# A two-step graph network: the next one-hot built ahead of split and join, the root's table first in the prologue, the tail tiles' P half stored first

## The diff under test

On VectorE the one-hot for the next iteration's first fetch is issued after `add_gathered`, ahead of `split_tiles` and `join_rows`, in the last quarter (u = 3) of each iteration; it was issued behind both. In the prologue `msgT` is cleared by VectorE ahead of its first statistics, not by ScalarE; ScalarE's first operation is a square root on a dummy tile. The loads of `w2` and `be2` move from ScalarE's queue to SyncE's. The turn of `w2` and the fold of `w2` into `w1` leave the projection's pipeline and run once the tables are staged, in the first iteration. `set_degrees` is issued after four of the seven first copies of parts. TensorE no longer waits for `fetch_ids` ahead of the first iteration, but in it. GpSimd makes `node_ids` ahead of its normalizations and sets the bias row of ones after them. In the tail of step 0 the two tiles' P halves are computed into one bank, added and stored, and then the Q halves in another bank.

```diff
@@ GpSimd
-            nc.gpsimd.memset(lhs[WINDOW + CE:K_PRE, :, :], 1.0).then_inc(bias_ready, 1)
-            pool.wait_ge(bias_ready, 1)
+            nc.gpsimd.iota(node_ids[:, :, :], ...).then_inc(ids_ready, 1)
             for b, (t0, n) in enumerate(BATCHES):
...
-            nc.gpsimd.iota(node_ids[:, :, :], ...).then_inc(ids_ready, 1)
+            pool.wait_ge(pool_norm_done, sum(dve_share(n) < n for _, n in BATCHES))
+            nc.gpsimd.memset(lhs[WINDOW + CE:K_PRE, :, :], 1.0).then_inc(bias_ready, 1)
+            pool.wait_ge(bias_ready, 1)
@@ ScalarE, prologue
-            act.dma_start(w2[:, :], we2).then_inc(w2_in, 16)
-            act.dma_start(be2_col[:, :], be2.rearrange("o c -> c o")).then_inc(w2_in, 16)
             act.wait_ge(consts_ready, 1)
-            clear_messages(msgT[:, :])
+            nc.scalar.activation(root_warm[:, :], eps[:, :], ACT.Sqrt)
             root(0, *BATCHES[0])
...
-                if b == TURN_AT:
-                    act.wait_ge(w2_turned, 1)
-                    nc.scalar.activation(w2T[:, :], bank[6][:, 0:C], ACT.Copy).then_inc(w2T_ready, 1)
-                if b == FOLD_AT:
-                    act.wait_ge(folded, 1)
-                    nc.scalar.activation(w21[:, :], bank[6][:, 2 * C:4 * C], ACT.Copy).then_inc(fold_ready, 1)
-                    nc.scalar.activation(be21[:, :], bank[6][0:1, 0:2 * C], ACT.Copy).then_inc(fold_ready, 1)
@@ ScalarE, send_tiles
-                act.wait_ge(tile_staged, s * TURNS + t + 1)
+                if n > 1 and s < STEPS - 1:
+                    act.wait_ge(tail_p_staged, s + 1)
+                else:
+                    act.wait_ge(tile_staged, s * TURNS + t + 1)
...
                     act.dma_start(p_tab[s + 1][rows, :]...).then_inc(p_stored[s + 1], 16)
-                    act.dma_start(q_tab[s + 1][rows, :]...).then_inc(q_stored[s + 1], 16)
                     if split:
                         nc.scalar.activation(p_parts[s + 1][:, bass.ds(t, n), 0, :], tile[:, 0:n, 0, :], ACT.Copy
                                              ).then_inc(first_parts, 1)
+                    if n > 1:
+                        act.wait_ge(tile_staged, s * TURNS + t + 1)
+                    act.dma_start(q_tab[s + 1][rows, :]...).then_inc(q_stored[s + 1], 16)
@@ ScalarE, ahead of the loop
                 act.wait_ge(p_staged, len(BATCHES))
-                for t0, n in BATCHES:
+                copy_turned()
+                for t0, n in BATCHES[:4]:
                     part_first(t0, n)
                 set_degrees()
+                for t0, n in BATCHES[4:]:
+                    part_first(t0, n)
+                copy_folded()
@@ TensorE, update_tiles
+                if n > 1 and s < STEPS - 1:
+                    for k, into, done in ((0, bank[6], tail_p_prod), (1, bank[7], tile_prod)):
+                        for j in range(n):
+                            nodes = slice((t + j) * P, (t + j + 1) * P)
+                            o = into[:, j * C:(j + 1) * C]
+                            nc.tensor.matmul(o, msgT[:, nodes], w21[:, k * C:(k + 1) * C], start=True, stop=False)
+                            last = nc.tensor.matmul(o, deg_one[0:1, nodes], be21[:, k * C:(k + 1) * C], start=False, stop=True)
+                        last.then_inc(done, 1)
+                    return
@@ TensorE, ahead of the loop and in its first iteration
-            pe.wait_ge(fold_ready, 3)
             pe.wait_ge(weights_in, 16 * W_DMAS)
+            turn_w2()
...
-                pe.wait_ge(fetch_ids_ready, 1)
+                fold_w2()
...
+                        if first and s == 0:
+                            pe.wait_ge(fetch_ids_ready, 1)
                         spread_ids(i + 1)
@@ VectorE, prologue and finish_tiles
+            nc.vector.memset(msgT[:, :], 0.0).then_inc(msg_zero, 1)
             tile_stats(0, *BATCHES[0])
...
+                if s < STEPS - 1 and n > 1:
+                    for k, made, source, done in ((0, (tail_p_prod, s + 1), bank[6], tail_p_staged),
+                                                  (1, (tile_prod, s * TURNS + t + 1), bank[7], tile_staged)):
+                        dve.wait_ge(*made)
+                        nc.vector.tensor_tensor(tile[:, 0:n, k, :], source[:, 0:n * C].rearrange("p (t c) -> p t c", t=n),
+                                                base_tab[:, bass.ds(t, n), k, :], ALU.add).then_inc(done, 1)
+                    return
@@ VectorE, windowed_iteration
                         add_gathered(s, seq, it, (u - 1) % U, opening)
+                    if u == U - 1 and not (last and s == STEPS - 1):
+                        build_src_onehot(s, i + 1, 0)
+                    if u == U - 1 and tile and not first_tile and s < STEPS - 1:
+                        split_tiles(s, i - LAG - 1)
                     if u in PE_GROUPS and not opening:
                         join_rows(s, i, PE_GROUPS.index(u))
-                    if u == U - 1 and tile and not first_tile and s < STEPS - 1:
-                        split_tiles(s, i - LAG - 1)
-                    if u == U - 1 and not (last and s == STEPS - 1):
-                        build_src_onehot(s, i + 1, 0)
```

More of the change, by code:

```diff
@@ L40 @@
 TURNS = LOOP_TILES + 1
-TURN_AT = 2
-FOLD_AT = 4
 assert len(BATCHES) == 7 and GROUPS % U == 0 and NP % 8 == 0 and CHUNK <= 512 and TAIL_TILES == 2 and N + WINDOW <= NP
@@ L68, in gnn_kernel @@
         eps = sb("eps", [P, 1])
+        root_warm = sb("root_warm", [P, 1])
         window_ids = sb("window_ids", [P, WINDOW])
@@ L130, in gnn_kernel @@
         weights_in = sem("weights_in")
-        w2_in = sem("w2_in")
         tables_in = sem("tables_in")
@@ L195, in gnn_kernel @@
         tile_prod = sem("tile_prod")
+        tail_p_prod = sem("tail_p_prod")
+        tail_p_staged = sem("tail_p_staged")
         tile_staged = sem("tile_staged")
@@ L202, in gnn_kernel @@
         TABLE_DMAS = [len(BATCHES)] + [TURNS] * (STEPS - 1)
-        W_DMAS, T_DMAS = 2 + 2 * U, 2
+        W_DMAS, T_DMAS = 4 + 2 * U, 2
         block = ctx.enter_context(nc.Block())
@@ L236, in _ @@
             sp.dma_start(fetch_src[:, :], src_row).then_inc(fetch_in, 16)
+            sp.dma_start(w2[:, :], we2).then_inc(weights_in, 16)
+            sp.dma_start(be2_col[:, :], be2.rearrange("o c -> c o")).then_inc(weights_in, 16)
             sp.dma_start(tail_rows[0:1, :], be2).then_inc(weights_in, 16)
@@ L318, in _ @@
             pool.wait_ge(ids_ready, 1)
-            nc.gpsimd.memset(lhs[WINDOW + CE:K_PRE, :, :], 1.0).then_inc(bias_ready, 1)
-            pool.wait_ge(bias_ready, 1)
+            nc.gpsimd.iota(node_ids[:, :, :], pattern=[[P, NODE_TILES], [0, P]], base=ID_BASE, channel_multiplier=1,
+                           allow_small_or_imprecise_dtypes=True).then_inc(ids_ready, 1)
             for b, (t0, n) in enumerate(BATCHES):
@@ L328, in _ @@
                     last.then_inc(pool_norm_done, 1)
-            nc.gpsimd.iota(node_ids[:, :, :], pattern=[[P, NODE_TILES], [0, P]], base=ID_BASE, channel_multiplier=1,
-                           allow_small_or_imprecise_dtypes=True).then_inc(ids_ready, 1)
+            pool.wait_ge(pool_norm_done, sum(dve_share(n) < n for _, n in BATCHES))
+            nc.gpsimd.memset(lhs[WINDOW + CE:K_PRE, :, :], 1.0).then_inc(bias_ready, 1)
+            pool.wait_ge(bias_ready, 1)
             def windowed_group(s, i, u, first):
@@ L383, in part_first @@
                                      ).then_inc(first_parts, 1)
-            def clear_messages(m):
-                nc.scalar.activation(m, iota_part[:, :].to_broadcast([P, NP]), ACT.Copy, scale=0.0).then_inc(msg_zero, 1)
             def root(b, t0, n):
@@ L423, in _, with copy_turned, copy_folded @@
             nc.scalar.activation(window_ids_ps, window_ids[:, :], ACT.Copy).then_inc(ids_placed, 1)
-            act.wait_ge(weights_in, 16 * W_DMAS)
-            nc.scalar.activation(tail_rows[0:1, :], tail_rows[0:1, :], ACT.Copy, scale=2.0).then_inc(fold_ready, 1)
+            def copy_turned():
+                act.wait_ge(w2_turned, 1)
+                nc.scalar.activation(w2T[:, :], bank[6][:, 0:C], ACT.Copy).then_inc(w2T_ready, 1)
+                act.wait_ge(weights_in, 16 * W_DMAS)
+                nc.scalar.activation(tail_rows[0:1, :], tail_rows[0:1, :], ACT.Copy, scale=2.0).then_inc(fold_ready, 1)
+            def copy_folded():
+                act.wait_ge(folded, 1)
+                nc.scalar.activation(w21[:, :], bank[6][:, 2 * C:4 * C], ACT.Copy).then_inc(fold_ready, 1)
+                nc.scalar.activation(be21[:, :], bank[6][0:1, 0:2 * C], ACT.Copy).then_inc(fold_ready, 1)
             def set_degrees():
@@ L463, in send_tiles @@
                                   ).then_inc(p_stored[s + 1], 16)
-                    act.dma_start(q_tab[s + 1][rows, :].rearrange("(t p) c -> p t c", t=n), tile[:, 0:n, 1, :]
-                                  ).then_inc(q_stored[s + 1], 16)
                     if split:
@@ L468, in send_tiles @@
```

(12 more changed lines are left out.)

## The computation

```python
h = jnp.maximum(_layernorm(x, axis=-1), 0.0)
x0 = x
for _ in range(2):                                   # MESSAGE_STEPS
    edge_input = jnp.concatenate([h[src], h[dst], edge_attr_32], axis=-1)
    m_ij = jax.nn.relu(edge_input @ We1 + be1) @ We2 + be2
    h = h + jax.ops.segment_sum(m_ij, dst, num_segments=N)
return x0 + h + bias
```

## Where the time went without the edit

| | before |
|---|---|
| time, median of 3 | 1009.57 us |
| profiled execution, its own time | 1009.95 us |
| span of its profile | 1008.0 us |
| PE busy | 916.1 us (91%) |
| POOL busy | 705.8 us (70%) |
| DVE busy | 568.5 us (56%) |
| ACT busy | 437.7 us (43%) |
| granted TensorE clock, mean | 0.967 |
| idle time of PE before the first half's fetches that DVE's `src_onehot` ended | 31.9 us |
| chain that ended last | PE 45%, DMA 28%, DVE 8%, issue 7%, POOL 7% |

### Profiler output for the unedited kernel

The page is one execution under the profiler, slowest core; times in us unless marked ns, Lnnn a source line. Parts: engine busy times, 40 slices in busy tenths (PEclk is TensorE's granted clock), DMA queues, the critical chain, the costliest instruction groups (busy, mean ns, idle before and its releaser), DMA issues.

```text
span 1008.0 us, 25699 instructions
## 1 busy us (share of the span) xinstructions
PE 916.1 (91%) x6730; PEld 708.4 (70%) x6730; DVE 568.5 (56%) x1279; ACT 437.7 (43%) x786; POOL 705.8 (70%) x755
## 2 busy tenths in 40 slices
PE   4399999999999999999997999999999999999997
PEld 4377767767767767767774677777777777777775
DVE  6366556556556556556553554656565555556553
ACT  5544434435435435435432344444444454444432
POOL 6677776776776776776733777777777777777773
PEclk9779999999999999999997998999999999999998
DMA  5534444434434434434422444444444444444431
GB/s 161 149 96 109 114 105 106 109 101 105 109 101 104 108 102 105 107 102 103 108 73 55 110 107 105 111 110 113 107 110 109 111 109 106 112 110 112 109 106 49
DMA packets 118485, 106.76 MB, mean 106 GB/s; under 512 B 53655, under 2 KB 86813, under 8 KB 118461
## 3 DMA queue, kind: packets, MB, share of 16 engines
q1 hardware_dynamic: 82204, 52.68, 20.0%
q0 software_dynamic: 23360, 47.89, 19.6%
q10 hardware_dynamic: 12896, 5.90, 2.0%
HBM read 98.18 MB, written 8.19 MB: 106 GB/s over the span
## 4 chain that ended last, share of the span: by engine, by line
PE 45%; DMA 28%; DVE 8%; issue 7%; POOL 7%; ACT 2%; DVEq 1%; SPq 0%; POOLq 0%; ACTq 0%
PE bank L598 23%; DMA gath<-p_tab,src_idx 20%; PE bank L588 8%; PE bank L618 7%; DMA src_idx<-src_groups 7%; POOL gath L338 6%; DVE src_onehot L817 2%; PE bank L624 2%; PE bank L641 2%; PE bank L642 2%; DVE gath L824 1%; DVE act_in L847 1%; DVE rest L798 1%; PE bank L534 1%; DVE p_parts L800 1%
## 5 line engine op out<-in xcount | busy, mean ns | idle before, releaser
L338 POOL DMA_INDIRECT gath<-p_tab,src_idx x730 | 689.6, 945 | 282.1 <-issue 192.9
L598 PE MATMUL bank<-p_parts,src_onehot 128*128 128x384 bf16 x1275 | 230.1, 332 | 35.5 <-DVE src_onehot L817 31.9
L447 ACT ACTIVATE act_in<-act_in 128x512 f32<-128x512 f32 x208 | 129.9, 625 | 284.1 <-DVE act_in L847 276.9
L588 PEld LDWEIGHTS bank<-rhs,lhs 97*128 97x128 f32 x1664 | 217.4, 195 | 30.8 <-ACT fetch_ids L499 11.0
L588 PE MATMUL bank<-rhs,lhs 97*128 97x128 f32 x1664 | 224.0, 278 | 16.4 <-ACT fetch_ids L499 10.8
L847 DVE TENSOR_TENSOR act_in<-bank,gath 128x512 f32<-128x512 f32 x208 | 142.4, 685 | 157.6 <-DMA gath<-p_tab,src_idx 113.3
L598 PE MATMUL bank<-p_parts,hT 128*128 128x384 bf16 x1275 | 229.5, 331 | 0.5 <-DVE gath L824 0.4
L618 PE MATMUL bank<-onehot,act_in 128*128 128x64 f32 x1664 | 210.7, 270 | 5.2 <-issue 4.0
L618 PEld LDWEIGHTS bank<-onehot,act_in 128*128 128x128 f32 x1664 | 204.3, 193 | 5.6 <-issue 5.6
L598 PEld LDWEIGHTS bank<-p_parts,src_onehot 128*128 128x128 bf16 x1275 | 120.7, 100 | 116.8 <-issue 41.6
L440 ACT ACTIVATE lhs<-dst_rows,window_neg 64x512 f32<-64x512 int32 x208 | 147.2, 708 | 68.4 <-DVE tile_out L890 64.3
(11 more groups left out here) (87 smaller groups left out, 305.9 us busy)
## 6 DMA issues: line engine op xcount, KB each, us to landing
dst_rows<-dst_row SPq DMA_DIRECT2D x208, 128.0 KB
lhs<-edge_t SPq DMA_DIRECT2D x208, 64.0 KB
gath<-p_tab,src_idx POOLq DMA_INDIRECT x730
rhs<-q_tab SPq DMA_DIRECT2D x208, 32.0 KB
src_idx<-src_groups SPq DMA_DIRECT2D x208, 2.0 KB
p_tab<-base_tab SPq DMA_DIRECT2D x6, 256.0 KB, 2.2
q_tab<-base_tab SPq DMA_DIRECT2D x6, 256.0 KB, 2.2
p_tab<-tile_out ACTq DMA_DIRECT2D x23, 64.0 KB
```

What stands on the lines that cost most here:

```text
L338: nc.gpsimd.indirect_dma_start(gath[:, u, j, :], None, p_tab[s], bass.IndirectOffsetOnAxis(ap=src_idx[:, u, j:j + 1], axis=0)).then_inc(ga ...
L447: nc.scalar.activation(act_in[:, u, :, :], act_in[:, u, :, :], ACT.Relu).then_inc(relu_done, 1)
L588: last = nc.tensor.matmul(bank[PRE_BANK[u]][:, j * C:(j + 1) * C], lhs[:, u, j * P:(j + 1) * P], rhs[:, u, :], start=True, stop=True)
L598: last = nc.tensor.matmul(fetched, src_onehots[u // SPREAD][:, t, :], p_parts[s][:, t, :, :].rearrange("p k c -> p (k c)"), start=(t == 0) ...
```

## A guess before measuring

TensorE was taken to pace step 0, with GpSimd's gathers the next limit and the pace of step 1. Loop 22, prologue 4.5 and step's end 2 us sum to 28.5 us, so 981 us; range 975 to 989 us.

## Timing with the edit

The edit saved 3.3% of the run time.

| | before | after |
|---|---|---|
| time, median | 1009.40 us (4 runs) | 976.33 us (4 runs, 973.91 to 977.0) |
| ratio to before, 95% interval | | 0.9668 [0.9651, 0.9685] |
| profiled execution, its span | 1009.95, 1008.0 us | 976.25, 974.3 us |
| PE busy; span less PE busy | 916.1; 91.9 us | 916.2; 58.1 us |
| first gather of step 0 starts | 30.59 us | 25.69 us |

The kernel became 3.3% faster. TensorE does the same work in the same busy time; what went is 33.8 us of its idle time, and the span fell by 33.7 us. The table cuts that sum, with one event of every iteration as a ruler (the transpose of the next ids, at the start of the last quarter): 5.60 us lie before iteration 0's, 0.67 us in iterations 1 to 4, 25.07 us in iterations 5 to 25, 2.34 us between the last one and the first gather of step 1, and nothing behind it.

A forecast was written before the change was run, and what follows sets the result against it.

The forecast's parts named there:

- The direction and the place: Step 0: TensorE sets the pace; its whole 1.12 us wait for the one-hot goes, making the iteration 17.74 us.
- the loop's term: Step 0's loop: 1.0 us less in each of the 22 iterations that hold a split, 22 us in all.
- The prologue's term: Prologue: msgT clearing, a table load and the fold leave the path; gathers start 4 to 5 us earlier, counted 4.5 us.
- The step's end: End of step 0: the first gather of step 1 and TensorE's fetch come earlier, counted as 2 us.
- the tail's own term: Step 0's tail: P ready after half of 4.67 us, first gather 2.5 us earlier, TensorE's fetch gaining 1.4 us.
- Nothing from the order in the second step: Step 1: no split there and gathers set the pace, so the new order gains nothing.
- The strongest way to a slower time: Split ahead of join holds rows and bank: 0.3 us lost in each of 48 iterations, 1017 us; slower 0.02.

## Afterwards

### Why the prediction was right, and where its terms were off

The main cause of the measured outcome: in the first message step TensorE stood for 1.12 us in every iteration, because VectorE built the next iteration's one-hot only behind the join and the three dependent operations of the split. With the one-hot ahead of them an iteration takes 17.68 us instead of 18.87 us in the mean, 25.1 us over the 21 iterations concerned. With only that order put back the kernel took 1003.4 us against 976.3 us; with only that order changed, the kernel before took 984.0 us against 1009.4 us.

- **The direction and the place** were right. The prediction said that TensorE paces the first step, that the whole wait goes, and that split and join end before TensorE is free. They end 1.27 us ahead of the next fetch, and that fetch no longer waits.
- **The size of the loop's term** was short. The prediction took 1.0 us off each of 22 iterations, 22 us, though its own reading gave 1.12, as a margin for GpSimd's gathers: 14 of them take 17.4 us. The margin wasn't needed. The iterations from the fifth on run at 17.67 to 17.68 us; the gain is 1.18 us in most and 1.19 us in the mean, as two of them had taken 18.93 and 19.02 us before. The wait gives 1.12 us of it; the rest is that the fetch, where it has no wait, starts 0.07 us before the matmuls ahead of it end. Over the 21 intervals concerned that makes 25.1 us. The 22nd iteration that holds a split, the last, gains in another place, in the step's end.
- **The prologue's term** was short, and here a step failed. The prediction had both starts right, VectorE's first message one-hot near 37.5 us and gathers 4 to 5 us earlier, but took the gathers as what the first step hangs on, and sized the term by them, 4.5 us. VectorE started at 37.46 us, 5.57 us earlier, the gathers 4.90 us earlier, and iteration 0, by the transpose of its ids on TensorE, was 5.60 us earlier. With the degrees set behind all seven copies again, VectorE's start and iteration 0 both came 1.19 us later and the first gather didn't move. So VectorE's start sets it. The 5.60 us are good to about a microsecond: three more kernels with the new prologue reached iteration 0 at 50.44 to 51.40 us, against 50.39 us. How the other 4.4 us divide among the removed table load, the clearing on another engine and the fold out of the pipeline was not run apart. In the trace, the first square root's result is read on VectorE at 6.12 us, where it was 9.83 us: 3.7 us of it are there.
- **A further 0.67 us** in iterations 1 to 4 was in no term. Nearly all of it lies in iteration 1, where TensorE passes from 1.2 to 2.4 GHz. Over the seven kernels it varied by up to 1.1 us (that iteration took 18.83 us before and 18.21 us after the change, and 17.72 us in a kernel with the changed prologue and VectorE's old order), nearly as much as its twelve matmuls of the first fetch did, so I put it down to where the clock rises and not to the change: this part of the gain is luck.
- **The step's end** was sized at 2 us and gave 2.3 us in the trace, but that is 1.9 us by the tail and 0.4 us ahead of it. With the tail alone put back the first gather came 2.0 us later behind the last message sum. The 0.4 us are what is left of more: in the kernel before, TensorE waited 0.83 us in the last iteration for a sum of messages that stood behind the one-hot on VectorE; that wait is gone, and with only the old order put back it returned. An idle stretch behind it is 0.3 us shorter, and eight matmuls at a slower clock took 0.7 us of it back. No term had any of this. The parts of the tail's own term were less good. The prediction let the P half be ready after half of 4.67 us; it took 2.96 us, as each narrow pair of matmuls takes 0.72 us where a wide one takes 1.15 us. So the gather gained 1.9 us and not 2.5 us, and TensorE's first fetch gained 0.3 us and not 1.4 us. That made no difference to the total, as the second step is as long as before from its first gather on: 466.3 us in both. That they agree so closely is partly chance, as the seven kernels spread from 465.8 to 467.3 us there.
- **Nothing from the order in the second step**: right. There gathers, loads of their indices and the issue between them make most of the chain that ended last, and the mean iteration is 17.5 us before and 17.4 us after. With the old order put back alone, the second step took 466.0 us from its first gather against 466.3 us.
- **The strongest way to a slower time**, a join held up by the split, did not occur: the split, ahead of the join, is through at 423.3 us, when the fetched rows are ready too, and the join ends 1.27 us before the bank is needed.

In all, 5.6 + 0.7 + 25.1 + 2.3 us give the 33.7 us by which the span fell; 28.5 us were forecast. 976.33 us is inside the range of 975 to 989 us, near its lower end: of the 5.2 us between the forecast gain and that of the spans, 3.1 us lie in the loop's term, 1.1 us in the prologue sized by the wrong start, and 1.0 us in iterations 1 to 4 and the step's end.

On the table load the trace and a page of the Trainium skill can be set side by side: "ScalarE: Activation LUTs", section "What ACT_TABLE_LOAD costs", has 1283 ns for the load and 1380 ns of drain beside it for each switch. The trace has the load at 1.28 us, as the page does, but no drain around it, and the measurement decides: in the kernel before, the clearing of `msgT` ended at 8.19 us, the load began at 8.20 us, and the root started at 9.50 us, 0.02 us behind its end. So the second load stood for 1.3 us of this path, and not for 2.66 us.

### What to carry to other kernels

When a busy engine waits a little in every iteration for an operation of an engine that idles, look at what the idle engine does just before that operation: here it was moved ahead of four operations that could wait, into the 3.9 us for which VectorE idled ahead of the join, at no cost. Such a wait came back in full here although the next limit lay only 0.25 us below the new pace (14 gathers in 17.43 us, against 17.68 us), with no other wait on the waiting engine in the stage; an allowance of 0.12 us an iteration for that limit was not needed. And where two starts move by different amounts, find which one the next stage hangs on before either is put into the sum.

### What the runs showed of the hardware

- TensorE's clock is at one of two levels, 0.50 (1.2 GHz) and 1.00 (2.4 GHz) of the granted clock, and at the start of the loop it rises at different points of the same work in different kernels. In the kernel after, TensorE had worked without a wait from 51.21 us on, at 0.50 up to 57 us and at 1.00 from 58 us on. The twelve matmuls of the first fetch took 2.99 us at a mean granted clock of 0.70 with the order put back, 3.47 us (0.59) in the kernel after, 4.02 us (0.50) with the degrees set last, and 2.12 us in the loop at 1.00. That is about a microsecond of scatter between kernels in a stretch that their edits leave as it was. The Trainium skill, "TensorE: Matmul & The Clock Gate", Part 1, has these two levels and a rise with activity; the traces agree.
- In the tail of the first step, behind 1.9 us of idle TensorE after the change and 2.2 us before it, the last eight message matmuls took 1.94 us at 0.50 in the kernel after, and 1.21 us at a mean granted clock of 0.83 in the kernel before. The narrow and wide matmuls behind them ran at 0.50 in both.
- On VectorE three loads of window bases in a row, behind its loop, hold it up for 1.6 us. Each takes its sequencer 0.6 us: 0.30 us of load, 0.19 us of register work, and the rest between them. It costs the kernel nothing as long as VectorE is ahead, and 1.2 us where it wasn't, with the join ahead of the one-hot.
